# A graph transformer with two routed feed-forwards on one core: x rows held in SBUF, first expert packs loaded a stage sooner, last stage unrolled

### What is the reference?

```python
# x (16, 512, 128) f32, adj (16, 512, 512) int32, 0 or 1
x = x + graph_attention_block(layernorm(x), adj)         # L0_gnn
x = x + routed(layernorm(x), 8 experts, top 2, H=256)    # L0_ffn, exact gelu
#     weight of an expert: exp(logit - best) / sum over all 8
h = einsum('rbnm,bmd->rbnd', [adj == r for r in 1..4], layernorm(x))
x = x + einsum('rbnd,rdo->bno', h, weight) + bias        # L1_gnn
x = x + routed(layernorm(x), 8 experts, top 2, H=512)    # L1_ffn, relu
#     weight of an expert: exp(logit - best) / sum over the best 2
```

### Which lines change?

`rows` holds all 16 graphs in SBUF (32 KB a partition) from `after_attention` on: `x1_d`, `x2_d`, their stores and their loads are gone. `Packs` holds the four pack buffers of the experts outside of the experts' stage; `after_attention` and `relations` load the first four packs once the table is ready, ahead of the zero tiles on the same queue. The weights are computed at the start of each experts' stage, not in the stage that follows. `finish` is unrolled, ScalarE scales the first result and VectorE adds. In `relations` the adjacency has three buffers in place of four, loaded one step later, and `rest` two in place of two per kind. Unused classes are removed.

```diff
 # after_attention
-                    if live(k - 3):
-                        store_x1(k - 3)
...
+                packs.load_first(sp, places)
                 places.sp_zero(sp)
...
-                    v.tensor_tensor(x1[:, b % X1], x1[:, b % X1], x0[:, b % X0], ALU.add).then_inc(x1_ready, 1)
+                    v.tensor_tensor(rows[:, b], rows[:, b], x0[:, b % X0], ALU.add).then_inc(x1_ready, 1)
...
+class Packs:
+    def __init__(self, c, nc, name, hc, pack_d):
+        self.pack_d = pack_d
+        self.pack = [c.enter_context(nc.sbuf_tensor(f"{name}pack{k}", [P, 4 * hc * P + hc + 1], F32R)) for k in range(DEEP)]
+        self.came = [c.enter_context(nc.semaphore(f"{name}came{k}")) for k in range(DEEP)]
+    def load(self, sp, places, k, tile):
+        e = sp.value_load(places.table[0:1, 0, tile], min_val=0, max_val=E_ - 1)
+        sp.dma_start(self.pack[k][:].bitcast(F32), self.pack_d[e]).then_inc(self.came[k], 16)
+    def load_first(self, sp, places):
+        sp.wait_ge(places.table_ready, 1)
+        for k in range(DEEP):
+            self.load(sp, places, k, slice(k, k + 1))
...
 # experts
-                    e = sp.value_load(table[0:1, 0, bass.ds(4 * i + c, 1)], min_val=0, max_val=E_ - 1)
-                    sp.dma_start(pack[k][:].bitcast(F32), pack_d[e]).then_inc(w_in[k], 16)
+                    if not (isinstance(i, int) and i == 0 and c < DEEP):
+                        packs.load(sp, places, k, bass.ds(4 * i + c, 1))
...
+                dve.wait_ge(exps, 1)
+                v.tensor_reduce(total[:], gap_exp[:, :, 0:weights.among], AX.X, ALU.add).then_inc(shares, 1)
+                dve.wait_ge(shares, 1)
+                v.reciprocal(inv[:], total[:]).then_inc(shares, 1)
+                dve.wait_ge(shares, 2)
+                v.tensor_tensor(weights.w[:], gap_exp[:, :, 0:2], inv[:].rearrange("p (t o) -> p t o", o=1).broadcast_to([P, B * NT, 2]), ALU.mult)
                 turned(0, 0)
...
+                nc.scalar.activation(gap_exp[:], weights.gaps[:], ACT.Exp).then_inc(exps, 1)
...
 # relations
-    XG, XO = 4, 5
+    XG, XO, ADJ = 4, 5, 3
...
-                    sp.dma_start(xg[:, b % XG], tiled(x1_d, b)).then_inc(x_in[b % XG], 16)
-                    q.load(sp, b % XG, b)
+                    for k in range(2):
+                        sp.dma_start(y[:, b % XG, k], results[k, b]).then_inc(y_in[b % XG], 16)
...
-                    if live(k + 2):
-                        load_adj(k + 2)
-                    if live(k - 3):
-                        store(k - 3)
+                    if live(k + 1) and k > 0:
+                        load_adj(k + 1)
+                packs.load_first(sp, places)
                 places.sp_zero(sp)
...
 # finish
+                def store(b):
+                    sp.wait_ge(out_ready, b + 1)
+                    sp.dma_start(out[b].rearrange("(t p) d -> p t d", p=P), rows[:, b]).then_inc(out_done, 16)
+                for b in range(B):
+                    if b >= DEPTH:
+                        store(b - DEPTH)
+                    for k in range(2):
+                        sp.dma_start(y[:, b % DEPTH, k], results[k, b]).then_inc(y_in[b % DEPTH], 16)
+                for b in range(B - DEPTH, B):
+                    store(b)
...
+                    for t in range(NT):
+                        at = y[:, b % DEPTH, 0, t]
+                        ins = nc.scalar.activation(at, at, ACT.Copy, scale=weights.w[:, b * NT + t, 0:1])
...
+                    for t in range(NT):
+                        v.scalar_tensor_tensor(out=rows[:, b, t], in0=y[:, b % DEPTH, 1, t], scalar=weights.w[:, b * NT + t, 1:2], in1=rows[:, b, t],
+                                               op0=ALU.mult, op1=ALU.add).then_inc(second_ready, 1)
+                    v.tensor_tensor(rows[:, b], rows[:, b], y[:, b % DEPTH, 0], ALU.add).then_inc(out_ready, 1)
```

More of the change, by code:

```diff
@@ L96, in gate @@
     eng.sem_inc(ticks, 1)
[L99 to L173, removed]
@@ L1027, in dve_tables @@
         own.wait()
-        own.done(v.tensor_copy(self.table[:], self.row[:]))
+        own.tell(v.tensor_copy(self.table[:], self.row[:]), self.table_ready, 1)
         by_row = lambda x: x.rearrange("p (j t) -> p j t", t=NT)
@@ L1036, in dve_tables, with after_attention @@
         own.wait()
-WAYS = 4
-QUADS = B // WAYS
-class Stage:
-    def __init__(self, i, s, off):
-        self.i, self.s, self.off = i, s, off
-        self.hs = (2 * s, 2 * s + 1)
-        self.pair = 2 * i + (2 * off + s)
-    def graph(self, h, plus=0):
-        return WAYS * self.i + (WAYS * self.off + h + plus)
-    def loads(self, each=16):
-        return each * self.i + each * (self.off + 1)
-def pipeline(eng, step):
-    step(0, Stage(0, 0, 0), None, None)
-    step(0, Stage(0, 1, 0), Stage(0, 0, 0), None)
-    with eng.Fori(0, QUADS - 1) as i:
-        step(i, Stage(i, 0, 1), Stage(i, 1, 0), Stage(i, 0, 0))
-        step(i, Stage(i, 1, 1), Stage(i, 0, 1), Stage(i, 1, 0))
-    last = QUADS - 1
-    step(last, None, Stage(last, 1, 0), Stage(last, 0, 0))
-    return step(last, None, None, Stage(last, 1, 0))
-def own_of(dve, sem, i, stages, counts):
-    before = 0
-    for stage, n in zip(stages, counts):
-        before += n * (2 * stage.off + stage.s) if stage else 0
-    if stages[0] is None:
-        before += 2 * counts[0]
-    if stages[1] is None and stages[0] is None:
-        before += 2 * counts[1]
-    return Own(dve, sem, i, 2 * sum(counts), before, sum(n for stage, n in zip(stages, counts) if stage))
-def after_attention(nc, x, xn_d, ctx_d, wo, bo, g1, c1, w1, b1, w2, b2, g2, c2, identf, route, x1_d, base, gaps, places):
+def after_attention(nc, x, xn_d, ctx_d, wo, bo, g1, c1, w1, b1, w2, b2, g2, c2, identf, route, rows, base, gaps, places, packs):
     gate_w, gate_b, xs_d = route
     FC = 4
-    CTX, XN, X0, X1, XO = 3, 5, 4, 3, 5
+    CTX, XN, X0, XO = 3, 5, 4, 5
     SENDS = 16 * 2 * NT
@@ L1140, in after_attention @@
         ctx_in, xn_in, x0_in = ([sem(f"{n}{h}") for h in range(k)] for n, k in (("ctx_in", CTX), ("xn_in", XN), ("x0_in", X0)))
-        x1_out, sent = [sem(f"x1_out{h}") for h in range(X1)], [sem(f"sent{h}") for h in range(XO)]
+        sent = [sem(f"sent{h}") for h in range(XO)]
         first_in, weights_in, consts, ready, dve_ready = (sem(n) for n in ("first_in", "weights_in", "consts", "ready", "dve_ready"))
@@ L1192, in _ @@
                         load_ctx(k + CTX)
-                    if live(k - 3):
-                        store_x1(k - 3)
                     if live(k + 1):
                         load_x0(k + 1)
+                packs.load_first(sp, places)
                 places.sp_zero(sp)
-                for h in range(X1):
-                    sp.wait_ge(x1_out[h], 16 * len(range(h, B, X1)))
                 for h in range(XO):
@@ L1289, in x_hat @@
                     for t in range(NT):
-                        ins = nc.scalar.activation(xo[:, b % XO, t, 0:D], x1[:, b % X1, t], ACT.Identity, bias=minus[:, b % 2, t:t + 1],
+                        ins = nc.scalar.activation(xo[:, b % XO, t, 0:D], rows[:, b, t], ACT.Identity, bias=minus[:, b % 2, t:t + 1],
                                                    scale=inv[2][:, b % 2, t:t + 1])
@@ L1605, in _, with __init__, experts @@
                         fed_up(k - 1, 3)
-def experts(nc, name, hc, func, places, xs_d, pack_d, y_d, identf):
+DEEP = 4
+class Packs:
[10 more added lines that the diff above has]
+            self.load(sp, places, k, slice(k, k + 1))
+class Weights:
+    def __init__(self, c, nc, name, gaps, among):
+        sb = lambda n, s: c.enter_context(nc.sbuf_tensor(name + n, s, F32))
+        self.gaps, self.among = gaps, among
+        self.w = sb("w", [P, B * NT, 2])
+def experts(nc, name, hc, func, places, packs, weights, xs_d, y_d, identf):
     H = hc * P
@@ L1629, in experts @@
         goal = sb("goal", [P, 2, NT], I32)
-        pack = [sb(f"pack{k}", [P, WIDTH], F32R) for k in range(DEEP)]
+        pack, w_in = packs.pack, packs.came
+        gap_exp, total, inv = sb("gap_exp", [P, B * NT, E_], F32), sb("total", [P, B * NT], F32), sb("inv", [P, B * NT], F32)
         xs = sb("xs", [P, DEEP, NT, TAGGED], F32)
@@ L1639, in experts @@
         ps_y = [pb(f"ps_y{h}", [P, TILE], F32) for h in range(2)]
-        x_in, w_in = [sem(f"x_in{k}") for k in range(DEEP)], [sem(f"w_in{k}") for k in range(DEEP)]
+        x_in, exps, shares = [sem(f"x_in{k}") for k in range(DEEP)], sem("exps"), sem("shares")
         y_out, y_free, goal_parts, goal_sum = (sem("y_out0"), sem("y_out1")), sem("y_free"), sem("goal_parts"), sem("goal_sum")
@@ L1847, in _ @@
                 back(TURNS, TAIL - 1)
-class Results:
-    def __init__(self, c, nc, fresh, name, ways, y_d, gaps, among):
-        sb = lambda n, s, d: c.enter_context(nc.sbuf_tensor(name + n, s, d))
-        sem = lambda n: fresh(name + n)
-        self.nc, self.ways, self.gaps, self.among = nc, ways, gaps, among
```

(176 more changed lines are left out.)

178 lines of the change are left out of this document (12 added, 166 removed).

### Where does the old version spend its time?

One profiled execution on the slowest core, in us unless ns is written; L12 is line 12 of the kernel. 1 busy time (PEld: TensorE's weight loads), 2 busy tenths in 40 slices (PEclk: granted clock), 3 DMA queues, 4 the chain that ended last, 5 costly groups with the idle time before them and its releaser, 6 DMA issues. The chain is left out here.

```text
span 1727.1 us, 30604 instructions
## 1 busy us (share of the span) xinstructions
PE 1394.4 (81%) x8621; PEld 849.1 (49%) x8621; DVE 1172.7 (68%) x4079; ACT 1010.1 (58%) x1949; POOL 988.8 (57%) x931
## 2 busy tenths in 40 slices
PE   2899999999999949999718777459997199999910
PEld 1343434433443327777516555327665177777710
DVE  5777777777777336999727776437775267777736
ACT  2277767767776626777516555347763087787710
POOL 5665676677652031777736777715777436666630
PEclk7599999999999969999859999879997599999965
DMA  6767667776764053452245665265642556666549
GB/s 207 208 196 188 211 172 230 206 231 186 233 176 135 20 146 112 131 136 90 72 163 188 205 206 182 98 195 179 192 131 64 189 185 237 224 230 238 195 125 290
DMA packets 214055, 302.41 MB, mean 175 GB/s; under 512 B 24100, under 2 KB 132392, under 8 KB 208936
## 3 DMA queue, kind: packets, MB, share of 16 engines
q1 hardware_dynamic: 187888, 244.01, 46.7%
q0 software_dynamic: 24064, 56.47, 9.9%
q10 hardware_dynamic: 1976, 0.42, 0.1%
HBM read 186.40 MB, written 114.15 MB: 174 GB/s over the span
## 5 line engine op out<-in xcount | busy, mean ns | idle before, releaser
L1657 POOL DMA_INDIRECT y_d<-e_ys,e_goal x312 | 325.1, 1042 | 208.1 <-DVE e_ys L1725 125.1
L549 DVE CUSTOM_DVE_ANT_0 a_junk<-a_s,a_nm 128x512 bf16<-128x512 f32 x512 | 333.8, 686 | 144.7 <-PE a_s L653 144.1
L464 ACT ACTIVATE a_pt<-a_s 128x512 f32<-128x512 f32 x512 | 277.1, 596 | 158.3 <-PE a_s L674 157.8
L1709 DVE TENSOR_TENSOR e_h_low<-e_h_full,e_h_high 128x512 fp32r<-128x512 f32 x234 | 162.5, 694 | 74.3 <-ACT e_h_full L1765 74.1
L1764 ACT ACTIVATE e_h_high<-e_ps_h,e_pack 128x512 fp32r<-128x512 f32 x234 | 163.5, 699 | 69.7 <-PE e_ps_h L1801 69.6
L653 PE MATMUL a_s<-a_ks,a_qs 48*128 48x512 f32 x512 | 191.9, 579 | 9.1 <-DVE a_parts L568 3.1
L1218 POOL DMA_INDIRECT xs_d<-f_xo,f_slot_i x128 | 124.1, 969 | 71.2 <-DVE f_slot_i L1448 36.2
L1765 ACT ACTIVATE e_h_full<-e_ps_h,e_pack 128x512 f32<-128x512 f32 x234 | 164.0, 701 | 0.0
L2043 POOL DMA_INDIRECT xs_d<-g_xo,g_slot_i x128 | 124.7, 974 | 41.7 <-issue 36.4
L684 PE MATMUL a_ps_c<-a_pt,a_va 128*32 128x512 f32 x1024 | 136.5, 604 | 0.0
L674 PE MATMUL a_s<-a_nm,a_eye_less 64*128 64x512 bf16 x512 | 131.2, 391 | 0.9
(11 more groups left out here) (298 smaller groups left out, 3167.8 us busy)
## 6 DMA issues: line engine op xcount, KB each, us to landing
e_pack<-split_d SPq DMA_DIRECT2D x39, 1026.5 KB, 5.4
qk_d<-a_parts SPq DMA_DIRECT2D x96, 256.0 KB, 3.9
e_xs<-xs_d SPq DMA_DIRECT2D x78, 260.0 KB
e_pack<-split_d SPq DMA_DIRECT2D x39, 513.5 KB, 3.7
a_adj_i<-adj SPq DMA_DIRECT2D x16, 1024.0 KB
a_qs<-qk_d SPq DMA_DIRECT2D x64, 192.0 KB, 4.1
a_ks<-qk_d SPq DMA_DIRECT2D x64, 192.0 KB, 4.9
adjT_d<-a_adjT SPq DMA_DIRECT2D x16, 512.0 KB, 6.8
```

Of the source, the lines that this page charges most:

```text
L464: nc.scalar.activation(pt[:, m], s2[hh][:], ACT.Exp).then_inc(exp_done, 1)
L549: nc.vector.tensor_tensor_reduce(out=junk[:, n % 4], in0=s1[bank["scores", u, j]][:], in1=mask_of(u // GROUPS)[:, qt], scale=1.0, scalar=- ...
L1657: g.indirect_dma_start(y_d, bass.IndirectOffsetOnAxis(goal[:, h, t:t + 1], 0), ys[:, h, t], None).then_inc(y_out[h], 16)
L1709: v.tensor_tensor(h_low[:, h, f], h_full[:, h, f], h_high[:, h, f].bitcast(F32), ALU.subtract).then_inc(low_sb, 1)
```

### What were the times without the change?

| what | before |
|---|---|
| median time | 1732.43 us |
| the profiled execution: time, span | 1729.08 us, 1727.1 us |
| TensorE busy | 1394.4 us (81%), mean granted clock 0.903 |
| VectorE, ScalarE, GpSimd busy | 1172.7, 1010.1, 988.8 us |
| HBM read, written | 186.40 MB, 114.15 MB |
| stages begin at (first DMA of the stage) | 611.5 `after_attention`, 890.5 first experts, 1126.3 `relations`, 1369.2 second experts, 1668.3 `finish` |

### What happened to the run time?

Change in run time: -0.7%.

The changed kernel takes 1718.08 us (median of six runs, 1714.19 to 1725.23) against 1729.95 us: a ratio of 0.993, 95% interval 0.9912 to 0.9948, so about 12 us less. The prediction was 1711 us, with a range of 1700 to 1723.

A forecast was written before the change was run, and what follows sets the result against it. It took TensorE or VectorE as the bound of the middle stages' steady parts and DMA as the last stage's. Gains of 14 + 2 + 3 + 2 = 21 us gave 1711 us, range 1700 to 1723.

The forecast's parts named there:

- The last stage: In `finish`, bound by DMA: 16.8 MB become 12.6 MB, about 46 us at 306 GB/s, 14 us less.
- The second experts: At the stage's start: second tile of rows no longer waits behind two packs, 5 us instead of 10.7, 6 us less.
- The first experts: At the stage's start: half-size packs no longer delay the second tile (7.4 us); 3 us less and no late zeros.
- `relations`: At the stage's start: four loads of x fall away, about 1 us each, of which 2 us less are counted.
- I take 4 us of the 6 back: At the second routing's end: zero tiles, issued until about 1367, queue behind 4.1 MB of packs; costs 4 us.

### Why the prediction fell inside its range, and which term was too small

The change keeps x in SBUF between the stages, loads four expert packs during the routing that comes before the experts, and unrolls the last stage. It was forecast at 21 us less (1711 us) and gave 12 us less (1718.08 against 1729.95 us), a little over half. The gains of the sum held within 2 us each. The price of the late zero tiles was mis-sized: 4 us were set for it, and it was 12.6 us.

**The main cause of the outcome.** The last stage loses a quarter of its bytes and 12 us, and the seams between the stages give about 11 us more. But the packs, loaded ahead of the ten zero tiles, make both routings end about 13 us later in sum, which takes back more than the early packs bring. With the zero tiles issued ahead of the packs and nothing else changed, the kernel takes 1711.38 us.

- *The last stage: forecast 14 us less, by its bytes at 306 GB/s.* It went from 58.8 to 46.5 us, 12.3 less, at 299 GB/s. Its new length was forecast at 46 us; the old one was taken as 60.1 us from a window that begins 1.3 us before the stage's first load. With a load of the old size put back into the unrolled stage it takes 58.4 us, so bytes and not unrolling are the cause.
- *The second experts: 6 us less at their start.* The second tile is turned 5.5 us after the first load, not 10.7, and the stage went from 299.2 to 293.8 us, 5.4 less. With early packs taken out it is 298.6 us again.
- *The first experts: 3 us less, and no late zeros.* The start gained 2.0 us (7.4 to 5.4 us). The zeros were late here too, which the prediction had ruled out: the gap from the last indirect store to the next stage's first load went from 6.1 to 9.4 us, and was 8.5 and 10.1 us in two more traces with the same order. The cause is the wait for the table and the packs' issues: the zeros were issued from 874.95 on, not 865.50. Issued at their old time from ScalarE's queue, beside the same packs, they leave the gap at 6.1 us.
- *`relations`: 2 us less at its start, for four loads of x.* First load to last indirect store went from 236.8 us to 233.7 us, and lies between 233.7 and 234.7 us in all six traces of changed kernels; the kernel before with an edit of one small copy has 236.0 us. So 1 to 3 us, as forecast. That the loads of x are the cause is not shown: the adjacency's three buffers and the weights' computation changed with them, and no run takes these apart.
- *The step that failed: "I take 4 us of the 6 back" for the zeros behind the packs.* It cost 9.3 us in the second routing (6.1 to 15.4 us) and 3.3 us in the first. The prediction set the issue of the last zero tile (1367 us) against the stage's end (1369 us) and gave the 4.1 MB ahead of it on the queue no time of their own. The issue was about right: it ended 16 us after the table, where 15 was forecast. But at full DMA load the zero tiles landed 8.9 to 11.5 us after their issue; in the kernel before the median was 3.7 us. The last one, issued at 1371.7, landed at 1380.9, and the next stage's first load came 2.0 us later, at 1382.9.

What the delay consists of was taken apart. Moving the zeros to ScalarE's queue at their old time, packs unchanged, leaves a gap of 11.4 us: 4 us were issue order. Issuing the zeros first leaves 9.4 us: then the zeros are clear, and the last indirect store lands among the packs' bytes, 5.6 us after the start of its issue where the kernel before has 1.9 us. Without early packs the gap is 6.0 us. By time the three kernels are 1710.54, 1711.38 and 1713.34 us, with intervals that overlap: that early packs gain anything, even well placed, is not shown. The Trainium skill, in DMA: Bandwidth & Descriptors, section "Issuing engines are not separate DMA queues", says that DMAs started by different engines run on the same 16 DMA engines and interleave. The trace agrees: with zeros on one queue and packs on the other, the last three zero tiles took 15.4 us and two packs 12.5 us to land, against 3.5 us for the last three zero tiles in the kernel before. The last 3 to 5 us in the second routing rest on single traces of these kernels; no run changed the packs' bytes and kept their number.

The sum by terms, from the traces: 12.3 + 5.4 + 2.0 + 3.1 less, 9.3 + 3.3 more, is 10.2 us less, against 11.9 by the medians. The first experts' pace is left out of it: GpSimd's 156 indirect stores took 154.7 us before and 162.7 us in the changed kernel's profiled run, but 156.6 us in another run with the same code up to there, and 157.9 us in a kernel that had none of the change but an edited copy. The stage itself took 240.4 us in that profiled run and 232.6 to 235.1 us in the other four traces with early packs, against 235.7 us before. So this is a spread of runs. It also is why that one trace shows only 3.9 us between the spans.

### What carries over to other kernels?

A prefetch that moves from a stage's start into the tail of the stage before is free only if that tail has spare DMA time and nothing behind it on its queue that the stage's end waits for. Compare landings and not issues: add up the megabytes issued before the last awaited DMA, divide by the rate of full engines (here about 380 GB/s with packs and zero tiles, by 7.27 MB in 19 us, but 299 GB/s in the last stage), and put the awaited DMAs first on the queue. Where a stage's DMA share is 1, count its bytes and leave its instructions alone.

### What did the runs show of the hardware?

GpSimd sets the pace of the first experts by four indirect stores for each tile. A store's issue takes 0.96 us, but some take up to 1.48 us. A copy of eight columns (the rows' tags) by VectorE, which often ran beside the long ones, was not the cause: with a maximum in its place the kernel took 1718.07 us against 1718.08, and the issues kept a mean of 1007 ns. What fits is VectorE's subtraction with both inputs in SBUF (`e_h_low`, 0.68 us). A long issue starts after the subtraction has begun and ends about 0.83 us after the subtraction ends. In the kernel with the whole change:

```profile
1012.00 0.68 DVE L1446 TENSOR_TENSOR e_h_low<-e_h_full,e_h_high 128x512 fp32r<-128x512 f32 x1
1012.09 1.42 POOL L1394 DMA_INDIRECT y_d<-e_ys,e_goal  x1 [0.30 <-issue]
```

12.68 + 0.83 = 13.51, which is 12.09 + 1.42. With the maximum in place of the copy:

```profile
1018.23 0.68 DVE L1446 TENSOR_TENSOR e_h_low<-e_h_full,e_h_high 128x512 fp32r<-128x512 f32 x1
...
1018.66 1.08 POOL L1394 DMA_INDIRECT y_d<-e_ys,e_goal  x1 [0.30 <-issue]
```

18.91 + 0.83 = 19.74, which is 18.66 + 1.08. An issue that starts before the subtraction takes 0.96 us (1013.82, with a subtraction at 1014.00). Counted over this stage in all eight traces, 222 of 1248 issues took more than 1.00 us; every one of them started while such a subtraction ran, and ended 0.83 to 0.84 us after it. Another 58 issues started during a subtraction and stayed short: it had at most 0.17 us left to run, or had begun at most 0.03 us before.

So the loop can lock into a phase in which one issue in four is long, or out of it. The stores of this stage took 153.9 to 162.7 us and the stage 232.6 to 240.4 us in the five traces with early packs. This was read from traces; no run moved the subtraction. The Trainium skill, in GPSIMD Engine Reference, section 1, Specifications, says that GpSimd's SBUF interfaces are shared with VectorE and contended by its instructions with two SBUF inputs or in a 2-port mode. The 222 long issues agree with it for the subtraction. The maximum that replaced the copy reads SBUF twice as well, so by this rule the run with it would not clear the tags' operation; that is shown by the issues that were long with no tags' operation starting in them (61 of 166 with the copy, 31 of 56 with the maximum).
